# A memory-matching kernel: one wait per pair taken off GpSimd, four head loads and the label loads put on ScalarE's queue, a small matmul group and the last stores moved

## Chip, cores and metric

The kernel runs on one core of a Trainium2 chip. The metric is the device time of one execution in microseconds, as the median over runs.

## What is computed

For each of 16 sequences there is a test feature map of 256 channels by 484 pixels (22 x 22) and there are 30 memory maps of the same shape. Cut to what matters:

```python
tr = tr / sqrt(einsum('bij,bij->bj', tr, tr))[:, None, :]   # every pixel's column to unit length
te = te / sqrt(einsum('bij,bij->bj', te, te))[:, None, :]
sim = einsum('bij,bik->bjk', te, tr)                        # 484 x (30 * 484) per sequence
p = softmax(softmax_temp * sim, axis=3)                     # over the 484 pixels of one memory map
pmt_down = einsum('mnij,mnj->mni', p, labels_down)          # labels, reduced to 22 x 22
pmt = bilinear(pmt_down, (88, 88))
mean, std = mean(pmt, axis=0), std(pmt, axis=0, ddof=1)     # over the 30 maps
return exp(20 / (1 + std ** 2) - 20) * mean + test_scores
```

## The kernel before

The unit of work is a **pair**, one memory map of one sequence: 480 in all, numbered q, with n the sequence, i a block of six pairs (0 to 4) and u the place within it (0 to 5). The program writes out every engine's order by hand, and semaphores tie the orders together.

TensorE scores a pair in four tiles of 121 test pixels (`scores`, L912). Each tile is six matmuls of 484 columns: values are split into a high part `hi` and a remainder `lo`, and the sum is high by high, low by high and high by low, each over two halves of the channels. Six PSUM banks are used in turn. ScalarE takes the exponential of each tile with its row sum (L511), and VectorE multiplies it by the labels and adds up (`weigh`, L765).

Preparing a pair starts long before. SyncE loads its 484 KB into one of 20 slots of `raw_all` (`load`, L319), 22 pairs ahead. ScalarE squares it 18 pairs ahead (`square`, L492) into one of two buffers `sq_all`. GpSimd adds the two channel halves of the squares (`add`, L643) into `own` or `mate`; transfers fold the partitions, and TensorE sums them in short matmuls with one-hot columns (`norm`, L883) once in six pairs, at u = 3 behind tile t = 1. VectorE computes inverse roots in small steps, SyncE stores them to DRAM (`keep_roots`, L335) and spreads each over 128 partitions (`spread`, L354). GpSimd multiplies the raw pair by it (`scale`, L649) into one of three buffers `tsc_all`. ScalarE rounds that to `hi` (L499), and VectorE takes the remainder `lo = tsc - hi` two pairs ahead (`take_rest`, L736), right behind tile 0 of the current pair. The semaphore `rest` counts those remainders.

GpSimd's order for pair q is: wait until `rest` has q + 3, that is until VectorE's remainder of this same slot is done; `add(q + 18)`, which itself waits for the square; `scale(q + 4)`, which itself waits for `rest` at q + 2, the remainder of the slot before, as its buffer comes free then.

Once a sequence the maps go out and come back shifted, GpSimd multiplies them (`pair_up`), VectorE adds up (`sum_up`), and TensorE upsamples in nine short matmuls (`lay_lines`, L927) at i = 2, u = 2, behind all four tiles. ScalarE copies the result out (`even`, L541) at the end of u = 3.

**Head.** SyncE issues the test features, loads 0 to 5, the 512-byte temperature, loads 6 to 9 and the two label loads (L323). ScalarE issues loads 10 and 11 on its own queue behind squares 4 and 5 (L551), and later 12 to 17. The sums of squares 0 to 5 give the first roots; SyncE stores them and waits, then spreads them to the test features and the first pairs. VectorE reduces the labels (`add_labels`) ahead of the copy of the second sums and the scaling of the test features.

**Tail.** The loops stand in two branches (`either`): with or without a guard on the maximum. Behind the branch, SyncE and ScalarE each store two of the four tiles of the last quotients (`keep_quotients`, L257), wait for all four, and issue the shifted loads (`neighbours`, L264 to L268).

Of the kernel before, what the change touches and what calls it, by code (L numbers as in the profile page):

```python
# [14 lines left out]
NMEM, NSEQ, C, WF, HF = 30, 16, 256, 22, 22  # L15
WL, HL = 88, 88
# [4 lines left out]
U = 6  # L21
# [20 lines left out]
REST = 2  # L42
# [4 lines left out]

FIRST = 3 * U
EARLY = 2 * U
NEAR = 10  # L50

FIN = 5
STEPS = 3
# [7 lines left out]
ROUND_DONE = 64  # L61
# [40 lines left out]
def build(nc, x, labels, test_feat, train_feats, temp, c_up, c_along, out):  # L102
    with ExitStack() as ctx:
# [213 lines left out]
        def _(sp):  # L317
# [3 lines left out]
            def labels_of(region, n):  # L321
                for h in range(2):
                    sp.dma_start(region[30 * h:30 * h + NMEM].rearrange("p y r x -> p y (r x)"), lab_v[n, h, :, :, WL:3 * WL]).then_inc(lab_in, 16)  # L323
# [52 lines left out]
            sp.dma_start(tempc[:, :], temp.rearrange("(o t) -> o t", o=1).broadcast_to((P, 1))).then_inc(const_in, 16)  # L376
            for q in range(U, NEAR):
                load(q, q, 0)
            labels_of(lab_first, 0)
            keep_roots(0, 0, 7)  # L380
            sp.wait_ge(rk_out, 64)
            spread_test(0)
# [20 lines left out]
            for q, n, par, i, u in slots():  # L403
# [15 lines left out]
                p = q + (SQUARE - 1)  # L419
# [63 lines left out]
        @block.scalar  # L483
        def _(act):
            def square(q):
                act.wait_ge(tr_in[q % RAW], q // RAW * 16 + 16)

                if q >= FIRST + 2:
                    act.wait_ge(added, q - 1 - FIRST)
                elif q >= 2:  # L490
                    act.wait_ge(rowed, q - 1)
                act.activation(sq[q % 2], raw[q % RAW], ACT.Square).then_inc(squared, 1)  # L492

            def round_up(q, s):

                act.wait_ge(mulled, q + 1)
                if q >= HI:
                    act.wait_ge(scored, q * JT + (SCORED0 - JT * (HI - 1)))
                act.copy(hi[s % HI], tsc[s % TSC]).then_inc(rounded, 1)  # L499

            def column(of, par, s, t):
                return of[:, par, t * NMEM + s % NMEM:t * NMEM + s % NMEM + 1]

            def exps(q, s, par, t, guarded):
                bank = s_bank[(s * JT + t) % BANKS]
                if guarded:
                    act.wait_ge(lowered, q * JT + (t + 1))
                    act.activation(bank, bank, ACT.Exp, bias=lows[:, t:t + 1], accum_out=column(den, par, s, t)).then_inc(exped, 1)
                else:
                    act.wait_ge(scored, q * JT + (SCORED0 + t + 1))  # L510
                    act.activation(bank, bank, ACT.Exp, accum_out=column(den, par, s, t)).then_inc(exped, 1)  # L511

            def square_test(n):
                act.wait_ge(te_in, n * 16 + 16)
                act.activation(te_sc, te_raw, ACT.Square).then_inc(te_squared, 1)

            def heat_test(n):

                act.wait_ge(evened, n + 1)
                act.wait_ge(te_rkb_in, n * 16 + 16)  # L520
                act.wait_ge(const_in, 16)
                act.activation(te_bank, te_rkb[:, :], ACT.Copy, scale=tempc[:, 0:1]).then_inc(te_heated, 1)

            def round_test(n, par):
                act.wait_ge(te_scaled, n * CC + CC)
                act.copy(te_hi[:, par * (CC * PIX):(par + 1) * (CC * PIX)], te_sc.rearrange("p c k -> p (c k)")).then_inc(te_rounded, 1)

            def air(b, x):

                act.wait_ge(own_out[x % HALF], moves(x))  # L530
                act.wait_ge(mate_out[x % HALF], moves(x))
                if x % FOLDS == 0:
                    act.wait_ge(root, b * RSQ)
                else:
                    act.wait_ge(folded, x - FOLD0)
                act.copy(fold_bank, halves[:, x % HALF, :]).then_inc(aired, 1)  # L536

            def even(n):
                act.wait_ge(lined, n + 2)
                act.wait_ge(mixed, n * MIX + MIX)  # L540
                act.copy(lines[:, :, 1:HF + 1], line_bank).then_inc(evened, 1)  # L541

            def certify(n):
                act.wait_ge(inverted, n + 2)
                act.wait_ge(blended, n * 2 + 2)
                act.activation(certain[:, :], inverse[:, :], ACT.Exp, scale=ALPHA, bias=bias[0:WL, 0:1]).then_inc(certified, 1)

            act.sem_inc(evened, 1)
            act.sem_inc(certified, 1)
            def load(q):  # L550
                act.dma_start(raw[q], tr_v[q, 0]).then_inc(tr_in[q], 16)  # L551

            square_test(0)
            for q in range(EARLY):
                square(q)
                if q >= EARLY - 2:
                    load(q + 2)
                elif q >= U - 2 and q < U:
                    load(q + (NEAR - U + 2))
            heat_test(0)  # L560
            act.wait_ge(rkb_in[0], 16)
            act.copy(first_rk, rkb[0][:, :]).then_inc(laid, 1)
            for q in range(EARLY + 2, SQUARE):
                load(q)
            act.wait_ge(te_scaled, CC)
            act.copy(te_hi[:, 0:CC * PIX].rearrange("p (c k) -> p c k", c=CC), te_first).then_inc(te_rounded, 1)
            act.wait_ge(first_scaled, 1)
            act.copy(hi[0], first_pair).then_inc(rounded, 1)  # L568
            round_up(1, 1)
            square(EARLY)  # L570
            round_up(2, 2)
            square(EARLY + 1)

            def sequences(guarded):
                for q, n, par, i, u in slots():
                    if i == 0 and u == 0:
                        act.wait_ge(divided, n * FIN + DIVIDED0)
                    exps(q, q, par, 0, guarded)

                    square(EARLY + 2 + 2 * q if q < 4 else q + SQUARE)  # L580
                    exps(q, q, par, 1, guarded)
                    if q < 4:
                        square(EARLY + 3 + 2 * q)
                    if u < FOLDS and q >= U:
                        air(q // U + 2, (q // U + 2) * FOLDS + u)
                    exps(q, q, par, 2, guarded)
                    round_up(q + ROUND, q + ROUND)
                    exps(q, q, par, 3, guarded)
                    if i == 1 and u == 0:
                        square_test(n + 1)  # L590
                    if i == 2 and u == 3:
                        even(n)
                    if i == 2 and u == 4:
                        heat_test(n + 1)
                    if i == 3 and u == 0:
                        round_test(n + 1, 1 - par)
                    if i == 3 and u == 5:
                        certify(n)

            either(act, sequences)  # L600
            keep_quotients(act, NSEQ, 0, (2, 3))
            act.wait_ge(quot_out, NSEQ * ROUND_DONE + 2 * ROUND_DONE)
            act.wait_ge(paired, NSEQ + 1)
            act.wait_ge(lined, NSEQ + 1)
            for kind in (3, 4):
                neighbours(act, 0, kind)
            even(NSEQ)
            certify(NSEQ)

# [2 lines left out]
        def _(pool):  # L612
# [59 lines left out]
            scale(3, 3, 1)  # L672

            for q, n, par, i, u in slots():

                pool.wait_ge(rest, q + (REST + 1))
                if q >= 4:
                    add(q + SQUARE)
                scale(q + SCALE, q + SCALE, (q + SCALE) // RK + 1)
                if q in (2, 3):  # L680
                    add(EARLY + 2 + 2 * q)
                    add(EARLY + 3 + 2 * q)
                if i == 1 and u == 0:
                    add_test(n + 1)
                if i == 2 and u == 0:
                    pair_up(pool, n)
                if i == 2 and u == 4:
                    mix(pool, n, 0)
                    mix(pool, n, 1)
                if i == 2 and u == 5:  # L690
                    mix(pool, n, 2)
                    mix(pool, n, 3)
                if i == 3 and u == 0:
                    mix(pool, n, 4)
                    gather(pool, n, 0)
                if i == 3 and u in (1, 2):
                    rest_test(n + 1, 1 - par, u - 1)
                if i == 3 and u == 3:
                    gather(pool, n, 1)
                    gather(pool, n, 2)  # L700
                if i == 4 and u == 1:
                    finish_map(pool, n)
# [168 lines left out]
        def _(pe):  # L871
# [72 lines left out]
            for q, n, par, i, u in slots():  # L944
                if i == 0 and u == 0:
                    pe.wait_ge(te_rounded, n + 1)
                for t in range(JT):
# [4 lines left out]
                        row(sq[p % 2], n_third, p % U).then_inc(rowed, 1)  # L952
                    if u == FOLDS and t == 1 and q >= U:
                        norm(q // U + 2, (q // U + 2) * FOLDS, n + 1 if i == 1 else None)
                if i == 2 and u == 2:
                    lay_lines(n)

            lay_lines(NSEQ)

# [17 lines left out]
```

## Time and profile before

| what | value |
|---|---|
| runs shown | 3: median 2681.79 us, 2680.69 to 2682.07 |
| the profiled execution's own time | 2680.27 us |
| its span | 2678.5 us, 47455 instructions |
| granted TensorE clock, mean | 0.992 |
| TensorE, VectorE, ScalarE, GpSimd busy | 98%, 84%, 83%, 70% |
| DMA | 608.86 MB, mean 227 GB/s |

PE is TensorE's matmuls and PEld its loads of the stationary tile; DVE, ACT, POOL and SP are VectorE, ScalarE, GpSimd and SyncE. A busy share is over the whole span. The chain that ended last is followed back from the last instruction, at each step to what released it. The sum of the prediction is made against the profiled execution, whose own time is 1.77 us above its span and 1.52 us below the median.

### The profile page before, as it was taken

The numbers are of one execution on the slowest core, as the hardware profiler recorded it, in microseconds if no ns is written. First come the engines' busy times: TensorE is split into PE (matmuls) and PEld (weight loads), VectorE is DVE, ScalarE is ACT, GpSimd is POOL, SyncE is SP. The second block draws the span as 40 slices with busy tenths as digits, with TensorE's granted clock in tenths as the row PEclk, the third lists the DMA queues.
The fourth block names the chain that finished last, engine by engine and source line by source line (L and its number), as shares of the span: only waits on it lengthen the run. The fifth ranks groups of instructions, "written<-read, shape, count | busy, mean of one in ns | idle before, by whom it ended". The sixth has DMA issues, their size and how long they took to land.

```text
span 2678.5 us, 47455 instructions
## 1 busy us (share of the span) xinstructions
PE 2635.7 (98%) x14154; PEld 2155.1 (80%) x14154; DVE 2262.1 (84%) x5665; ACT 2224.5 (83%) x5145; POOL 1867.9 (70%) x1219
## 2 busy tenths in 40 slices
PE   6999999999999999999999999999999999999996
PEld 4888888888888888888888888888888888888885
DVE  4988888888888888888888888888888888888887
ACT  6888888888888888888888888888888888888885
POOL 3776766767677677676767667676676766767675
PEclk8999999999999999999999999999999999999998
DMA  9999999899999999999999999998999999999997
GB/s 290 221 229 225 224 231 233 220 226 228 230 221 228 228 222 237 228 221 228 225 233 226 222 226 231 229 228 223 230 222 229 232 226 223 225 231 232 221 228 180
DMA packets 303742, 608.86 MB, mean 227 GB/s; under 512 B 52392, under 2 KB 233360, under 8 KB 303481
## 3 DMA queue, kind: packets, MB, share of 16 engines
q1 hardware_dynamic: 301943, 601.58, 92.9%
q10 hardware_dynamic: 1538, 4.22, 0.4%
q8 instruction: 112, 1.84, 0.3%
q14 instruction: 149, 1.22, 0.2%
HBM read 513.17 MB, written 3.52 MB: 193 GB/s over the span
## 4 chain that ended last, share of the span: by engine, by line
PE 97%; DVE 1%; DMA 1%; ACT 1%; issue 1%; SPq 0%; POOL 0%; ACTq 0%
PE banks L912 94%; PE banks L883 2%; DMA raw_all<-L_conv_train_feats 0%; DVE banks L765 0%; ACT banks L511 0%; PE banks L927 0%; DVE lo_all L736 0%; DMA rkd<-rk_rows 0%; DMA rkb<-rkd 0%; PE banks L893 0%; ACT hi_all L499 0%; DMA other<-quotd 0%; ACT sq_all L492 0%; POOL tsc_all L649 0%; SPq L319 0%
## 5 line engine op out<-in xcount | busy, mean ns | idle before, releaser
L765 DVE CUSTOM_DVE_ANT_0 banks<-banks,labb 121x484 f32<-121x484 f32 x1920 | 1269.3, 666 | 369.5 <-ACT banks L511 338.0
L511 ACT ACTIVATE banks<-banks 121x484 f32<-121x484 f32 x1920 | 1076.7, 561 | 401.1 <-PE banks L912 397.0
L912 PE MATMUL banks<-hi_all,te_hi 128*121 128x484 f32 x3840 | 1164.7, 384 | 6.4 <-ACT hi_all L568 6.4
L912 PE MATMUL banks<-hi_all,te_lo 128*121 128x484 f32 x3840 | 1155.2, 382 | 0.0
L912 PE MATMUL banks<-lo_all,te_hi 128*121 128x484 f32 x3840 | 1154.5, 382 | 0.0
L649 POOL TENSOR_TENSOR tsc_all<-raw_all,rkb 128x968 f32<-128x968 f32 x483 | 1103.4, 2285 | 63.8 <-DMA rkb<-rkd 54.0
L912 PEld LDWEIGHTS banks<-hi_all,te_hi 128*121 128x121 f32 x3840 | 692.0, 182 | 159.6 <-issue 19.7
L912 PEld LDWEIGHTS banks<-lo_all,te_hi 128*121 128x121 f32 x3840 | 700.2, 182 | 144.3
L912 PEld LDWEIGHTS banks<-hi_all,te_lo 128*121 128x121 f32 x3840 | 699.7, 182 | 143.9
L736 DVE TENSOR_TENSOR lo_all<-tsc_all,hi_all 128x968 fp32r<-128x968 f32 x481 | 614.9, 1278 | 0.1
L643 POOL TENSOR_TENSOR own<-sq_all 128x484 f32<-128x484 f32 x240 | 295.9, 1233 | 392.1 <-DVE lo_all L736 392.1
L643 POOL TENSOR_TENSOR mate<-sq_all 128x484 f32<-128x484 f32 x240 | 296.0, 1233 | 332.2 <-DVE lo_all L736 329.7
L492 ACT ACTIVATE sq_all<-raw_all 128x968 f32<-128x968 f32 x498 | 499.5, 1003 | 15.6 <-DMA raw_all<-L_conv_train_feats 7.7
L499 ACT CAST hi_all<-tsc_all 128x968 fp32r<-128x968 f32 x482 | 478.6, 993 | 1.4 <-POOL tsc_all L649 1.3
L511 ACT ACTIVATION_READ_ACCUMULATOR banks<-banks 121x1 f32 x1920 | 363.9, 190 | 0.0
L765 DVE DVE_READ_ACCUMULATOR2_ANT num<- 121x1 f32 x1920 | 267.7, 139 | 0.0
L741 DVE TENSOR_TENSOR own<-banks,own 128x484 f32<-128x484 f32 x237 | 154.9, 654 | 0.0
L536 ACT COPY banks<-halves 128x484 f32<-128x484 f32 x237 | 132.9, 561 | 8.2 <-issue 7.9
L727 DVE SCALAR_TENSOR_TENSOR banks<-banks,root_r 128x121 f32<-128x121 f32 x246 | 79.3, 322 | 0.2
L725 DVE TENSOR_TENSOR banks<-banks,root_r 128x121 f32<-128x121 f32 x246 | 73.6, 299 | 3.0
L883 PEld LDWEIGHTS banks<-own,hots 128*32 128x32 f32 x1896 | 45.1, 109 | 27.5 <-issue 26.1
L883 PE MATMUL banks<-own,hots 128*32 128x121 f32 x1896 | 65.4, 271 | 0.3 <-DVE own L741 0.3
(75 smaller groups left out, 548.8 us busy)
## 6 DMA issues: line engine op xcount, KB each, us to landing
raw_all<-L_conv_train_feats SPq DMA_DIRECT2D x494, 484.0 KB, 8.6
rkb<-rkd SPq DMA_DIRECT2D x485, 242.0 KB, 6.5
labb<-labd SPq DMA_DIRECT2D x482, 228.8 KB
halves<-own SPq DMA_DIRECT2D x240, 121.0 KB, 8.2
halves<-mate SPq DMA_DIRECT2D x239, 121.0 KB, 9.3
own<-mate SPq DMA_DIRECT2D x239, 121.0 KB, 5.7
te_both<-L_conv_test_feat SPq DMA_DIRECT2D x17, 484.0 KB, 10.3
te_both<-L_conv_train_labels SPq DMA_DIRECT2D x32, 226.9 KB, 8.0
```

Of the source, the lines that this page charges most:

```text
L492: act.activation(sq[q % 2], raw[q % RAW], ACT.Square).then_inc(squared, 1)
L499: act.copy(hi[s % HI], tsc[s % TSC]).then_inc(rounded, 1)
L511: act.activation(bank, bank, ACT.Exp, accum_out=column(den, par, s, t)).then_inc(exped, 1)
L536: act.copy(fold_bank, halves[:, x % HALF, :]).then_inc(aired, 1)
L643: pool.tensor_tensor(to, sq[s % 2][:, 0, :], sq[s % 2][:, 1, :], ALU.add).then_inc(added, 1)
L649: pool.tensor_tensor(tsc[s % TSC], raw[s % RAW], rkb[s % RK][:, :].rearrange("p (o k) -> p o k", o=1).broadcast_to((P, CC, PIX)), ALU.mult ...
L727: dve.scalar_tensor_tensor(out=n_z, in0=n_y, scalar=-0.5, in1=root_r[:, :], op0=ALU.mult, op1=ALU.mult).then_inc(root, 1)
L736: dve.tensor_tensor(lo[s % LO], tsc[s % TSC], hi[s % HI].bitcast(F32), ALU.subtract).then_inc(rest, 1)
L741: dve.tensor_tensor(own[:, x % OWN, :], fold_bank, own[:, x % OWN, :], ALU.add).then_inc(folded, 1)
L765: dve.tensor_tensor_reduce(out=s_bank[(s * JT + t) % BANKS], in0=s_bank[(s * JT + t) % BANKS], in1=labb[s % LAB][:, :], scale=1.0, scalar=0.0,
L883: mm = pe.matmul(n_bank[32 * g:32 * g + 32, 0:JP], hots[:, 31 - U:63 - U] if r == FOLDS else hots2[:, 30 - 2 * r:62 - 2 * r], te_ss[:, at] ...
L912: mm = pe.matmul(s_bank[(s * JT + t) % BANKS], te_part(te, par, c, t), part[:, c, :], start=(k == 0), stop=(k == 5))
```

## The change

GpSimd's wait on `rest` at each pair goes; those in `scale` stay. `lay_lines(n)` moves from behind pair (i = 2, u = 2) to behind `norm` in pair (i = 2, u = 3), behind tile 1. In the head, loads 8 and 9 go from SyncE's queue to ScalarE's: loads 8 to 11 are issued there behind squares 2 to 5. The two label loads go there too, behind squares 4 and 5. In the tail, ScalarE's stores of quotients, its waits and its shifted loads go into the branch, ahead of the jump out of it.

```diff
-NEAR = 10
+NEAR = 8
@@ block.sync
             for q in range(U, NEAR):
                 load(q, q, 0)
-            labels_of(lab_first, 0)
             keep_roots(0, 0, 7)
@@ block.scalar
                 if q >= EARLY - 2:
                     load(q + 2)
-                elif q >= U - 2 and q < U:
-                    load(q + (NEAR - U + 2))
+                elif q >= 2 and q < U:
+                    load(q + (NEAR - 2))
+                if q >= U - 2 and q < U:
+                    h = q - (U - 2)
+                    act.dma_start(lab_first[30 * h:30 * h + NMEM].rearrange("p y r x -> p y (r x)"),
+                                  lab_v[0, h, :, :, WL:3 * WL]).then_inc(lab_in, 16)
@@ end of sequences(guarded), then behind the branch
+                keep_quotients(act, NSEQ, 0, (2, 3))
+                act.wait_ge(quot_out, NSEQ * ROUND_DONE + 2 * ROUND_DONE)
+                act.wait_ge(paired, NSEQ + 1)
+                act.wait_ge(lined, NSEQ + 1)
+                for kind in (3, 4):
+                    neighbours(act, 0, kind)
             either(act, sequences)
-            keep_quotients(act, NSEQ, 0, (2, 3))
-            act.wait_ge(quot_out, NSEQ * ROUND_DONE + 2 * ROUND_DONE)
-            act.wait_ge(paired, NSEQ + 1)
-            act.wait_ge(lined, NSEQ + 1)
-            for kind in (3, 4):
-                neighbours(act, 0, kind)
@@ block.gpsimd
             for q, n, par, i, u in slots():
-                pool.wait_ge(rest, q + (REST + 1))
                 if q >= 4:
                     add(q + SQUARE)
@@ block.tensor
                     if u == FOLDS and t == 1 and q >= U:
                         norm(q // U + 2, (q // U + 2) * FOLDS, n + 1 if i == 1 else None)
-                if i == 2 and u == 2:
-                    lay_lines(n)
+                        if i == 2:
+                            lay_lines(n)
```

## Rows read from the trace of the kernel before

**Rows 1.** Page, part 4: the chain that ended last, by line

```profile
PE banks L912 94%; PE banks L883 2%; DMA raw_all<-L_conv_train_feats 0%; DVE banks L765 0%; ACT banks L511 0%; PE banks L927 0%; DVE lo_all L736 0%; DMA rkd<-rk_rows 0%; DMA rkb<-rkd 0%; PE banks L893 0%; ACT hi_all L499 0%; DMA other<-quotd 0%; ACT sq_all L492 0%; POOL tsc_all L649 0%; SPq L319 0%
```

**Rows 2.** Busy time by stretch: us, PE, PEld, DVE, ACT, POOL busy, clock, DMA share, GB/s

```profile
11.00:13.00 2.00, 1.43 (x32) 0.73 (x24) 0.00 (x0) 1.82 (x2) 0.00 (x0) 1.00 0.28 95
33.18:2656.50 2623.32, 2622.99 (x13927) 2146.97 (x13928) 2245.25 (x5620) 2205.27 (x5123) 1860.97 (x1202) 1.00 0.94 228
```

**Rows 3.** Who waited for whom, whole span: us in total, times, longest us

```profile
POOL own L643 <- DVE lo_all L736: 392.1, 205, 3.1
...
POOL mate L643 <- DVE lo_all L736: 329.7, 216, 2.7
...
PEld banks L912 <- DVE num L765: 3.2, 17, 0.2
```

**Rows 4.** Groups of instructions (page, part 5)

```profile
L649 POOL TENSOR_TENSOR tsc_all<-raw_all,rkb 128x968 f32<-128x968 f32 x483 | 1103.4, 2285 | 63.8 <-DMA rkb<-rkd 54.0
...
L736 DVE TENSOR_TENSOR lo_all<-tsc_all,hi_all 128x968 fp32r<-128x968 f32 x481 | 614.9, 1278 | 0.1
```

**Rows 5.** Timeline around two pairs: start us, us, what

```profile
1006.95 2.27 POOL L649 TENSOR_TENSOR tsc_all<-raw_all,rkb 128x968 f32<-128x968 f32 x1
...
1008.17 2.07 DVE L736 TENSOR_TENSOR lo_all<-tsc_all,hi_all 128x968 fp32r<-128x968 f32 x1
...
1012.80 1.00 ACT L492 ACTIVATE sq_all<-raw_all 128x968 f32<-128x968 f32 x1
...
1013.66 1.16 DVE L736 TENSOR_TENSOR lo_all<-tsc_all,hi_all 128x968 fp32r<-128x968 f32 x1
```

**Rows 6.** Timeline of TensorE's loads of stationary tiles (PEld), within one sequence

```profile
876.29 0.57 PEld L883 LDWEIGHTS banks<-own,hots 128*32 128x32 f32 x24 [0.35 <-issue]
...
908.84 0.57 PEld L883 LDWEIGHTS banks<-own,hots 128*32 128x32 f32 x24 [0.35 <-issue]
909.38 0.23 PEld L883 LDWEIGHTS banks<-te_ss,hots 128*32 128x32 f32 x8
...
938.97 0.21 PEld L927 LDWEIGHTS banks<-gram,up 110*32 110x32 f32 x12 [0.34 <-issue]
...
939.30 0.28 PEld L912 LDWEIGHTS banks<-hi_all,te_hi 128*121 128x121 f32 x2
...
942.12 0.57 PEld L883 LDWEIGHTS banks<-own,hots 128*32 128x32 f32 x24 [0.33 <-issue]
942.88 0.29 PEld L912 LDWEIGHTS banks<-hi_all,te_hi 128*121 128x121 f32 x2 [0.19 <-issue]
```

**Rows 7.** Chain in order of time, head: start us, us, what

```profile
3.85 8.20 DMA raw_all<-L_conv_train_feats
...
18.40 5.43 DMA rkd<-rk_rows
...
24.23 4.86 DMA rkb<-rkd
```

**Rows 8.** Timeline, head: square 2, and the first load issued on ScalarE's queue

```profile
8.29 1.01 ACT L492 ACTIVATE sq_all<-raw_all 128x968 f32<-128x968 f32 x1 [0.17 <-DMA raw_all<-L_conv_train_feats]
...
10.88 0.39 ACTq L551 DMA_DIRECT2D raw_all<-L_conv_train_feats  x1
```

**Rows 9.** DMA view from 11 to 15 us: all packets, then the one queue that had any (SyncE's)

```profile
DMA packets 440, 1.04 MB, mean 260 GB/s; under 512 B 172, under 2 KB 172, under 8 KB 440
...
q1 hardware_dynamic: 440, 1.04, 65.9%
```

**Rows 10.** Chain in order of time, tail: start us, us, what

```profile
2657.76 5.46 issue
...
2663.83 1.45 DMA quotd<-quot
...
2667.27 3.13 DMA other<-quotd
```

**Rows 11.** Timeline, tail: SyncE's two stores of the last quotients

```profile
2661.01 0.69 SPq L257 DMA_DIRECT2D quotd<-quot  x2
```

## Prediction

> **What bounds the kernel now.** I read the page first, then the stretches, then the waits. The chain that ended last runs 94% over TensorE's score matmuls, L912 [rows 1]. By stretch it is sharper: from the first score to the last, 33.18 to 2656.5, TensorE works 2622.99 of 2623.32 us, while VectorE, ScalarE and GpSimd work 2245, 2205 and 1861 [rows 2]. TensorE waited for VectorE 17 times, 3.2 us in all [rows 3]. So the program is a head of 33.2 us, a TensorE loop of 2623 us and a tail of 22.0 us (2678.5 - 2656.5). An edit counts only if it shortens head or tail, takes TensorE time out of the loop, or disturbs so much that TensorE waits.
>
> **The wait on GpSimd.** GpSimd waits for the remainder 205 times before adds into own and 216 times before adds into mate, 721.8 us in all [rows 3]. All of that idle time is off the chain, so its removal brings nothing by itself. What it does is to let the add start beside `take_rest`. The two do not overlap: take_rest, 1.16 us alone at 1013.66, took 2.07 at 1008.17, where the scale that began at 1006.95 ran 2.27 us, until 1009.22; take_rest ended 1.02 us behind that [rows 5]. Whichever begins first goes on, and the other stands still. The mean take_rest is 1278 ns [rows 4] against that 1.16 alone, so VectorE loses (1.278 - 1.16) x 481 = 57 us this way today, hidden. After the change the order of each pair is a race. The square ends at 1012.80 + 1.00 = 1013.80, and take_rest began at 1013.66 [rows 5]: VectorE wins by 0.14 us, the add then stands until take_rest is done and starts where it starts now. Only where VectorE is late, as in the pair of 1008.17, held up by an overrunning scale, does the add go first; it is half a scale in size, 1.2 us. VectorE's idle time in the loop is 2623 - 2245 = 378 us [rows 2], 0.79 us a pair: less than one lost add, so a late pair can pass lateness on to the next; but it would take 378 / 1.2 = 315 lost pairs of 480 to fill it. TensorE uses six banks in turn at 2623 / 1920 = 1.37 us a tile, so a bank has 8.2 us for scores, exponential and weighing. Each of the three keeps pace with the tiles, so takes 1.37 us at most, and some 4 us are left for lateness. Bounds: nothing at best, 1 us on each of 16 sequences, 16 us, at worst short of saturation. I take +0.3 us, near nothing, by the 3.2 us of waits in rows 3.
>
> The Trainium skill has this as a rule (SBUF — State Buffer, Who interferes with whom): a VectorE instruction with two SBUF inputs contends with a GpSimd instruction that reads SBUF, and the loser fully blocks. The trace agrees, by the 2.07 us above. Taken for every pair it would be the slow rival below; taken only where VectorE is late it changes my sum by the 0.3.
>
> **Lines behind the sums.** TensorE leaves the 121-column tiles twice in a sequence's third block. Between the sums at 876.29 and 908.84 lie 32.55 us; between 908.84 and 942.12 lie 33.28 [rows 6]. The 0.73 more holds the eight test loads at 909.38 (0.2) and the lines: 0.53 us a sequence. Of that, the loads idle 0.34 us before the lines begin [rows 6], a change-over that the sums pay too (0.33 at 942.12). The lines themselves take from 938.97 to 939.30. The sums' way back has 0.19 us idle, the lines' only 0.06. Placed behind the sums, the lines need no change-over: at best they cost 0.14 and save 0.39 a sequence. Against it, the waits of lay_lines are then taken in while TensorE runs tiny matmuls instead of long ones, which can cost as much as is saved: at worst 0.05 a sequence is lost. Sixteen times: 6.2 saved to 0.8 lost. I take 0.14 saved, 2.2 us, nearer the lower end, since nothing in the trace shows two such groups back to back with waits between.
>
> **The head.** The chain there is load 5 (landed at 12.05), squares, roots, their store (18.40, 5.43 us until landed), the spreads (4.86) [rows 7], test features, and the first score at 33.18 [rows 2]. The 3 KB store is slow because loads 6 to 9 and the labels stand in front of it on SyncE's queue. Now only 6 and 7 do. A small store on a quiet queue lands in 1.45 us [rows 10]. So the store gives between 0 and 4.0 us. It won't be quiet: loads 8 to 11 and the labels move the same bytes on the same 16 engines. I take 2.4. Load 5 may be later: ScalarE now issues load 8 behind square 2, which begins at 8.29 [rows 8], so at about 8.4. Before, a load issued there at 10.88 [rows 8] moved nothing until 15: SyncE's queue carried all 440 packets from 11 to 15 [rows 9]. With the same delay of 4 us load 8 starts at 12.4, behind load 5 and inside the stretch from 11 to 13 where the DMA share is only 0.28 [rows 2]. I take 0.3 us for that, and 0.3 more for the spreads, beside which loads 12 and 13 now come earlier. The label issues (2 us of queue time) lie behind squares 4 and 5, where ScalarE waits for loads anyway. Sum: 1.8 saved, bounds 1.5 lost to 4 saved.
>
> The Trainium skill says that each DMA engine takes packets from its queues in turn (DMA: Bandwidth & Descriptors, Queues, rings and completion order). If load 8 shared from about 9.4 on, load 5's remaining 2.65 us would take up to twice that and the head would save nothing; rows 9 show no such sharing within 4 us of the issue.
>
> **The tail.** ScalarE's stores wait for the jump: 5.46 us of "issue" from 2657.76, then the last store lands at 2663.83 + 1.45 = 2665.28 [rows 10]. The quotients were there at 2661.01, when SyncE issued its two [rows 11]. Issued then, ScalarE's stores land with SyncE's, which queue behind the last loads; I read these as in place at about 2664. Saved: 0.7 to 2.2, I take 1.3. The jump moves behind ScalarE's shifted loads, into the 3.13 us in which they land [rows 10], plus 2.4 us until the copy of the lines; at 5.46 us it just fits.
>
> **Sum:** +0.3 - 2.2 - 1.8 - 1.3 = -5.0 us. 2680.27 - 5.0 = 2675.3 for the profiled execution; the median lies 1.5 above it, so 2676.8.
>
> **Rivals.** A measurement of this kernel can tell about 0.2%, 5.4 us, from no change. *All three gains near their upper ends:* 4 + 6.2 + 2.2 = 12.4 at most; half-way from my 5.0 to it is 8.7, so 2673.1. For it: loop waits of TensorE are nil, so every saved change-over counts. Against it: the queues stay full. Chance 0.40 that the sum passes 5.4. *GpSimd wins the race* (the slower side): each lost add delays take_rest by 1.2 us, the next pair is late again, and the scale behind it (2.29 us [rows 4]) blocks too. It decides once over 315 pairs are lost. If all are lost, VectorE works 2245 + 480 x 1.2 - 57 = 2764 in the loop, and the time is 2682 + 141 = 2823; if it only lasts through blocks where VectorE has other work, TensorE waits perhaps 1 us twice a sequence, 32 us, less the other 5.3: 2708. For it: the 57 us of today, and slack below one add. Against it: the 0.14 us lead, and the 4 us of banks. Chance 0.10. *The change moves waits only:* the DMA engines are the head's bound, the waits eat the lines' gain, and only the tail's 1.3 is left: 2680.5. It belongs to "same". With my own sum, 0.50.
>
> **Range.** 2671.5 to 2684: the bounds' likely part below, and above it lost gains with a few us of waits; the lock-up at 2708 stays outside.
>
> **What would show it.** Right: take_rest's mean stays under 1.4 us and GpSimd's wait for it turns into longer adds; TensorE's first score at about 31.4; the steps between the sums near 33.1 instead of 33.28; no idle of 0.34 before the lines; ScalarE's last stores at about 2661 less the shift; loop without TensorE waits. Wrong: take_rest over 2 us in most pairs, or TensorE waiting for VectorE by tens of us; load 5 landing behind 13; a first score at 33 or later; the idle moved in between sums and lines.

## The result and the profile after

The changed kernel takes 2772.85 us (median of 4 runs, 2753.21 to 2784.89) against 2681.93 us before: ratio 1.033, 95% interval 1.0301 to 1.0359. The forecast was 2676.8 us, 2671.5 to 2684, with 0.10 for slower: wrong in sign and by 96 us. The profiled execution took 2784.89 us, its span is 2783.1 us. Its runs also scatter over 32 us, where those of before scatter over 3.5.

I read it in the same order as before. The loop first, as busy time by stretch, with the columns of [rows 2]:

```profile
33.71:2761.20 2727.49, 2652.10 (x13927) 2173.78 (x13928) 2417.85 (x5620) 2205.30 (x5123) 2146.70 (x1201) 0.99 0.91 219
```

The loop is 104.2 us longer than in [rows 2] (2623.3). Head and tail hardly moved. TensorE, which had worked 2622.99 of 2623.32 us, now stands still for 75.4, and its own busy time is 29 us longer for the same matmuls. VectorE is busy 173 us more but still idle for 310: it is not the bound. Who waited for whom (us in total, times, longest):

```profile
POOL own L647 <- ACT sq_all L491: 348.3, 182, 8.1
...
POOL mate L647 <- ACT sq_all L491: 167.4, 183, 2.2
...
PE banks L885 <- DVE own L743: 74.7, 33, 3.4
```

GpSimd no longer waits for VectorE but for the square, as the edit says (compare [rows 3]). The third row is new: 33 times TensorE stands still in front of the short sums (L885), because VectorE's fold (L743) is not done: 74.7 of the 75.4 us. By block, some 34 us stand in front of the sums of block 0 (15 waits), 24 in block 2 (10) and 15 in block 4 (6), the rest in block 1. These are the groups of VectorE that grew most (busy us, mean ns):

```profile
L738 DVE TENSOR_TENSOR lo_all<-tsc_all,hi_all 128x968 fp32r<-128x968 f32 x481 | 741.0, 1540 | 0.0
...
L791 DVE TENSOR_TENSOR quot<-quot 121x120 f32<-121x120 f32 x17 | 32.2, 1895 | 0.6
...
L789 DVE TENSOR_SCALAR quot<-dsum 121x4 f32<-121x4 f32 x17 | 20.6, 1213 | 0.6
```

take_rest grew from 1278 ns [rows 4] to 1540, 126 us in all. Two tiny instructions of `finish`, 172 and 283 ns before, now take 1213 and 1895. Here is one `finish`, which stands in block 0, and what follows, in order of time (start us, us):

```profile
897.62 1.23 POOL L647 TENSOR_TENSOR own<-sq_all 128x484 f32<-128x484 f32 x1 [1.03 <-ACT sq_all L491]
897.65 1.22 DVE L789 TENSOR_SCALAR quot<-dsum 121x4 f32<-121x4 f32 x1
...
898.81 2.28 POOL L653 TENSOR_TENSOR tsc_all<-raw_all,rkb 128x968 f32<-128x968 f32 x1
898.91 2.31 DVE L791 TENSOR_TENSOR quot<-quot 121x120 f32<-121x120 f32 x1
...
901.73 1.15 DVE L738 TENSOR_TENSOR lo_all<-tsc_all,hi_all 128x968 fp32r<-128x968 f32 x1
...
904.01 0.65 DVE L743 TENSOR_TENSOR own<-banks,own 128x484 f32<-128x484 f32 x1
...
904.71 0.57 PEld L885 LDWEIGHTS banks<-own,hots 128*32 128x32 f32 x24 [2.61 <-DVE own L743]
```

GpSimd's add begins 0.03 us ahead of L789, and L789 ends with it; the scale begins 0.10 us ahead of L791, and L791 ends 0.13 us behind it. So four numbers a row cost the time of an add, and 120 numbers that of a scale: 1.05 + 2.03 us. The fold of the same pair comes that much later, and TensorE waits for it. In the kernel before the same place looked like this (the sums that follow are those at 876.29 in [rows 6]):

```profile
871.50 0.17 DVE L787 TENSOR_SCALAR quot<-dsum 121x4 f32<-121x4 f32 x1
871.71 0.28 DVE L789 TENSOR_TENSOR quot<-quot 121x120 f32<-121x120 f32 x1
872.49 1.16 DVE L736 TENSOR_TENSOR lo_all<-tsc_all,hi_all 128x968 fp32r<-128x968 f32 x1
873.73 1.24 POOL L643 TENSOR_TENSOR own<-sq_all 128x484 f32<-128x484 f32 x1 [3.05 <-DVE lo_all L736]
874.77 0.65 DVE L741 TENSOR_TENSOR own<-banks,own 128x484 f32<-128x484 f32 x1
```

The 3.05 us for which GpSimd stood still there kept it off VectorE's way through `finish`. The fold ended at 874.77 + 0.65 = 875.42, only 0.87 us ahead of the sums; the trace has the same 0.87 us in all 15 sequences that have sums in block 0 (the first has none).

In blocks 2 and 4 it is mostly take_rest itself that grows. This is the second pair of block 2 (place 1) in one sequence of the changed kernel:

```profile
791.20 1.62 POOL L274 TENSOR_TENSOR prods<-one,other 110x660 f32<-110x660 f32 x1
...
792.03 5.26 DVE L738 TENSOR_TENSOR lo_all<-tsc_all,hi_all 128x968 fp32r<-128x968 f32 x1
792.77 1.25 POOL L647 TENSOR_TENSOR mate<-sq_all 128x484 f32<-128x484 f32 x1
793.96 2.31 POOL L653 TENSOR_TENSOR tsc_all<-raw_all,rkb 128x968 f32<-128x968 f32 x1
...
804.51 0.83 PE L885 MATMUL banks<-own,hots 128*32 128x121 f32 x24 [2.09 <-DVE own L743]
```

take_rest stands behind three GpSimd instructions one after the other, `pair_up`'s product, the add and the scale, until 796.27, and ends 1.02 us later. With the wait in place the add could not follow the product before take_rest was done. At this place take_rest takes 4.30 us in the mean of the 16 sequences, 1.93 before; in the third pair of block 4 (place 2) 3.02, 1.42 before. So its growth is not spread over all pairs. Its shortest, median and longest time, in ns, are:

```profile
L738 DVE TENSOR_TENSOR lo_all<-tsc_all,hi_all x481: 1152/1164/5277, 34.9 to 2759.2; 128x968 fp32r<-128x968 f32 x161
```

The median was 1161 before and the longest 2620; 99 of the 481 take over 2 us now, 24 did before.

The Trainium skill (SBUF — State Buffer, Who interferes with whom) names a tensor_scalar too as able to enter a two-port mode and so to contend with GpSimd, beside the instruction with two SBUF inputs; L789 and L791 agree with it, by 1213 and 1895 ns.

The stretches around such a wait show the rest of the loss (columns as in [rows 2]):

```profile
896.00:901.00 5.00, 5.00 (x24) 4.19 (x23) 4.86 (x7) 4.72 (x11) 3.97 (x3) 1.00 1.05 291
901.00:904.70 3.70, 1.51 (x7) 0.91 (x5) 3.70 (x10) 2.15 (x5) 1.91 (x3) 1.00 0.83 263
...
906.10:909.50 3.40, 3.40 (x10) 2.68 (x9) 2.58 (x5) 1.55 (x3) 0.19 (x1) 0.50 1.05 257
909.50:912.90 3.40, 3.40 (x17) 2.82 (x16) 1.72 (x6) 2.31 (x6) 0.00 (x0) 1.00 0.95 261
```

After TensorE idled for 2.2 us and had worked again for 1.4, the granted clock was 0.50 (the 1.2 GHz level) for 3.4 us: 10 matmuls instead of 17. Over the whole loop the trace has 75 us at that level, in 19 stretches behind such waits. 75.4 idle + 75 / 2 = 113 us, less the 6 us that the lines save (e6), is 107; measured 104 (2727.49 - 2623.32).

### The profile page after: what moved, and what is told of

It reads as the page before. It is cut to its first block, busy times and chain, and to the rows that moved or that the text cites. A ratio compares the mean times of both kernels' runs of the same rounds, so it can differ in the third digit from the quotient of the medians.

```text
span 2783.1 us, 47214 instructions
## 1 busy us (share of the span) xinstructions
PE 2664.9 (96%) x14154; PEld 2181.9 (78%) x14154; DVE 2434.7 (87%) x5665; ACT 2224.6 (80%) x5145; POOL 2154.8 (77%) x1219
## 4 chain that ended last, share of the span: by engine, by line
PE 85%; DVE 8%; issue 4%; ACT 2%; DMA 1%; SPq 0%; ACTq 0%; DVEq 0%
PE banks L914 82%; DVE banks L767 3%; PE banks L885 3%; DVE lo_all L738 1%; DVE own L743 1%; ACT banks L510 1%; DVE quot L789 1%; ACT hi_all L498 1%; DVE num L767 0%; DVE rden L781 0%; DMA halves<-mate 0%; DVE quot L784 0%; DMA raw_all<-L_conv_train_feats 0%; DVE gram L796 0%; DMA labb<-labd 0%
## 5 line engine op out<-in xcount | busy, mean ns | idle before, releaser
L653 POOL TENSOR_TENSOR tsc_all<-raw_all,rkb 128x968 f32<-128x968 f32 x483 | 1169.1, 2421 | 79.8 <-DMA rkb<-rkd 76.0
L914 PEld LDWEIGHTS banks<-hi_all,te_hi 128*121 128x121 f32 x3840 | 699.8, 184 | 162.4 <-issue 15.4
L914 PEld LDWEIGHTS banks<-hi_all,te_lo 128*121 128x121 f32 x3840 | 706.8, 184 | 146.2
L738 DVE TENSOR_TENSOR lo_all<-tsc_all,hi_all 128x968 fp32r<-128x968 f32 x481 | 741.0, 1540 | 0.0
L647 POOL TENSOR_TENSOR own<-sq_all 128x484 f32<-128x484 f32 x240 | 434.7, 1811 | 349.4 <-ACT sq_all L491 348.3
L647 POOL TENSOR_TENSOR mate<-sq_all 128x484 f32<-128x484 f32 x240 | 425.9, 1774 | 176.4 <-ACT sq_all L491 167.4
L743 DVE TENSOR_TENSOR own<-banks,own 128x484 f32<-128x484 f32 x237 | 155.0, 654 | 0.0
L885 PE MATMUL banks<-own,hots 128*32 128x121 f32 x1896 | 70.1, 284 | 74.7 <-DVE own L743 74.7
L885 PEld LDWEIGHTS banks<-own,hots 128*32 128x32 f32 x1896 | 48.1, 114 | 104.4 <-DVE own L743 88.7
```

The costliest lines, as they stand in the source:

```text
L647: pool.tensor_tensor(to, sq[s % 2][:, 0, :], sq[s % 2][:, 1, :], ALU.add).then_inc(added, 1)
L653: pool.tensor_tensor(tsc[s % TSC], raw[s % RAW], rkb[s % RK][:, :].rearrange("p (o k) -> p o k", o=1).broadcast_to((P, CC, PIX)), ALU.mult ...
L738: dve.tensor_tensor(lo[s % LO], tsc[s % TSC], hi[s % HI].bitcast(F32), ALU.subtract).then_inc(rest, 1)
L743: dve.tensor_tensor(own[:, x % OWN, :], fold_bank, own[:, x % OWN, :], ALU.add).then_inc(folded, 1)
L885: mm = pe.matmul(n_bank[32 * g:32 * g + 32, 0:JP], hots[:, 31 - U:63 - U] if r == FOLDS else hots2[:, 30 - 2 * r:62 - 2 * r], te_ss[:, at] ...
L914: mm = pe.matmul(s_bank[(s * JT + t) % BANKS], te_part(te, par, c, t), part[:, c, :], start=(k == 0), stop=(k == 5))
```

## The experiments

The chip's runs of the kernel before gave medians of 2681.57 to 2682.11 us in the three groups; each ratio is against those of its own group.

**e1: only the wait put back.**

```diff
             for q, n, par, i, u in slots():
+                pool.wait_ge(rest, q + (REST + 1))
                 if q >= 4:
```

> The changed kernel with the per-pair wait of GpSimd put back, the other three edits kept. Theory A (the removed wait alone makes the loss: GpSimd's adds and scales now stand beside VectorE's end-of-sequence work, VectorE comes late to the fold in front of the sums, TensorE waits there and its clock drops): all of the loss goes, 2676 us, since the lines behind the sums save 16 x 0.34 = 5 us and head and tail give about nothing (first score at 33.7 instead of 33.2 us, tail 0.2 us shorter). Theory B (the lines or the new transfers make part of the loss): over 2690.

2675.74 us, ratio 0.9977 (0.9967 to 0.9986). Putting the wait back takes 97 us off (2772.85 - 2675.74), more than the whole loss of 91, and the rest of the change is a small gain. TensorE's loop:

```profile
34.28:2652.80 2618.52, 2617.30 (x13927) 2148.94 (x13928) 2244.72 (x5620) 2205.42 (x5123) 1859.25 (x1201) 1.00 0.95 228
```

It is 4.8 us shorter than before, with the clock at 1.00. Theory A stands, B falls.

**e2: only the wait taken out of the kernel before.**

```diff
             for q, n, par, i, u in slots():
-
-                pool.wait_ge(rest, q + (REST + 1))
                 if q >= 4:
```

> The kernel before with only GpSimd's per-pair wait taken out. Theory A: 2760 to 2790 us, as the whole change or about 5 us more, and TensorE waiting for VectorE's fold in front of the sums some 30 times by 2 to 4 us. Theory B: under 2740.

2762.63 us, ratio 1.0287 (1.0269 to 1.0305), with 62.0 us of waiting for the fold:

```profile
PE banks L882 <- DVE own L740: 62.0, 35, 3.3
PE banks L926 <- DVE gram L793: 25.2, 13, 17.0
```

So the wait alone makes 81 us of loss, and taken out beside the other three edits 97. The runs of the two kernels overlap (2751.92 to 2772.24 and 2753.21 to 2784.89); whether the lines behind the sums make a late fold dearer stays open. The second row shows another meeting point: with the lines at their old place TensorE waits there too, for `sum_up`, 12 times by 0.65 to 0.89 us, of which it idled 0.34 before; the wait of 17.0 is the tail. In the changed kernel only the wait in the tail is left.

**e3: the wait at three pairs of 30.**

```diff
+                if (i, u) in ((0, 2), (2, 2), (4, 1)):
+                    pool.wait_ge(rest, q + (REST + 1))
                 if q >= 4:
```

> The changed kernel with the wait put back at only 3 of 30 pairs: behind VectorE's finish (block 0, place 2), behind its sum_up (block 2, place 2) and behind its label reduction (block 4, place 1). Theory A: nearly all of the loss goes, 2676 to 2690 us, with the two small finish instructions back at 0.17 and 0.28 us. Theory C (the race of the add with take_rest at ordinary pairs is what loads VectorE until it is the bound, as the slow rival of the prediction has it): 27 of 30 pairs still race, so over 2750.

2694.52 us, ratio 1.0043 (1.0028 to 1.0059), a little outside the 2676 to 2690 expected. Three waits of 30 win back 78 of the 97 us. The two small instructions are back:

```profile
L793 DVE TENSOR_TENSOR quot<-quot 121x120 f32<-121x120 f32 x17 | 4.8, 284 | 0.6
...
L791 DVE TENSOR_SCALAR quot<-dsum 121x4 f32<-121x4 f32 x17 | 2.9, 172 | 0.6
```

take_rest is still long, 1487 ns in the mean. What is left of the loss is 18.4 us of shorter waits for the fold, with no stretch at half clock inside the loop; take_rest is the only group of VectorE that is still much longer than before:

```profile
PE banks L887 <- DVE own L745: 18.4, 14, 1.7
```

Theory C falls: with 27 of 30 pairs racing, the program loses 19 us against e1, not 97.

**e4: the wait for the weighing in front of take_rest.**

```diff
             for q, n, par, i, u in slots():
+                pool.wait_ge(summed, q * JT + (SUMMED0 + 1))
                 if q >= 4:
```

> The changed kernel with GpSimd waiting at each pair for VectorE's first weighing of that pair, one instruction ahead of take_rest, so that the add still races with take_rest at every pair but no longer stands beside what VectorE does ahead of that weighing. Theory A: 2676 to 2690 us. Theory C: over 2740, as every take_rest is still raced. A third reading, that GpSimd only wins the race because it is a full pair early: near 2680 with take_rest's mean under 1.4 us.

2688.87 us, ratio 1.0026 (1.0015 to 1.0038). Every add may still race with take_rest (mean 1394 ns, between 1280 in e1 and 1540), yet 84 of 97 us are back. The waits for the fold that are left:

```profile
PE banks L886 <- DVE own L744: 16.3, 12, 1.5
```

Of these, 11 stand in block 2, behind the place where take_rest is held up by up to three GpSimd instructions (4.17 us in the mean here); block 0 has none. So e4 clears what VectorE does between two pairs, and what it still loses against e1, 13 us, stands in block 2. The third reading, with its 1.4 us and some 2680, is not excluded by this run: the mean fits it, the time lies 9 us over it.

**e5: the sums one tile later, the wait still off.**

```diff
-                    if u == FOLDS and t == 1 and q >= U:
+                    if u == FOLDS and t == 2 and q >= U:
```

> The changed kernel, wait still off, with TensorE's sums (and the lines with them) one tile later: behind tile 2 instead of tile 1 of place 3. VectorE's work and the race stay as they are. Theory A (the loss reaches TensorE only where the sums wait for VectorE's late fold, and long waits also drop the clock): each of the some 34 waits gets 1.3 us shorter, many fall under 2 us, behind which e3 and e4 show no drop of the clock, so 2772 - 34 x 1.3 - some 20 to 30 of clock = 2695 to 2725. Theory C (VectorE is the bound over the whole loop): no change, over 2755.

2708.73 us, ratio 1.0108 (1.0092 to 1.0123): 64 us back, though VectorE is as loaded as ever (busy 2441 us over the whole span, 2435 in the changed kernel; take_rest 1613 ns). The waits are as many but half as long:

```profile
PE banks L885 <- DVE own L743: 31.6, 33, 1.9
```

And there is 3.4 us at half clock in the whole loop instead of 75. So in the changed kernel the loss goes through that one meeting point, and long waits cost more than their length.

**e6, e7, e8: the other three edits alone, on the kernel before.** Their diffs are those of the change.

> The kernel before with only the lines moved behind the sums. In the changed kernel's trace sums and lines together take TensorE's loads 1.47 us where the sums alone take 1.28, so 0.19 instead of 0.53: 0.34 x 16 = 5.4 us saved, 2676.6. If the lines' own waits ate the gain, 2682.

2676.78 us, ratio 0.9983 (0.9974 to 0.9992). From the first to the last score load the loop is 2617.2 us instead of 2623.2, so 0.38 us a sequence. TensorE's stationary loads in one sequence (start us, us):

```profile
940.03 0.57 PEld L883 LDWEIGHTS banks<-own,hots 128*32 128x32 f32 x24 [0.62 <-DVE own L741]
940.58 0.28 PEld L927 LDWEIGHTS banks<-gram,up 110*32 110x32 f32 x12
940.78 0.15 PEld L927 LDWEIGHTS banks<-one,up 110*32 110x32 f32 x6
```

The lines follow the sums without the idle 0.34 us of [rows 6].

> The kernel before with only the head's edit (loads 8 to 11 and labels on ScalarE's queue). From the changed kernel's trace: the store of the first roots still takes 5.75 us, first score at 33.7 instead of 33.2 us: 0 to 1 us slower, 2682.5. By the prediction's step it would be 1.8 us faster.

2680.43 us, ratio 0.9996 (0.9987 to 1.0005): no difference. First score at 33.6 us; the chain of its head, for [rows 7]:

```profile
3.35 7.51 DMA raw_all<-L_conv_train_feats
...
18.63 5.95 DMA rkd<-rk_rows
```

The store of the first roots takes 5.95 us instead of 5.43, though two loads and the labels no longer stand ahead of it on its queue. In the runs with the old head, e2, e6, e8 and e9, it took 4.53 to 5.63 us and the first score came at 34.3, 33.7, 35.2 and 35.5 us; in all runs with the new head the store took 4.68 to 6.63 us. The head scatters by more than the edit could bring.

> The kernel before with only the tail's edit (ScalarE's last stores and loads ahead of the jump). From the changed kernel's trace: the last store leaves ScalarE 0.65 us behind the quotients but lands 3.09 us later, so 0.2 us saved, 2681.7. By the prediction's step 1.3 us saved, 2680.6.

2681.99 us, ratio 1.0000 (0.9991 to 1.0009). The changed kernel's tail shows why, in the chain in order of time (for [rows 10]):

```profile
2765.82 0.61 ACTq L257
...
2766.47 3.09 DMA quotd<-quot
```

The jump's 5.46 us are gone from the chain, but the store issued 2.2 us earlier takes 3.09 instead of 1.45 us to land (3.27 in e8's own trace). That the last loads still in the queues hold it up is argued, not tried.

**e9: VectorE late by itself, wait in place, on the kernel before.** One instruction more; its result is read by nothing.

```diff
                     if i == 0 and u == 1:
                         finish(n, 1 - par)
+                        dve.wait_ge(spending, n)
+                        dve.reciprocal(spent[:, :, :], ones[:, :].rearrange("p (o k) -> p o k", o=1).broadcast_to((WL, 5, GX * UPS))).then_inc(spending, 1)
```

> The kernel before, wait in place, with one more VectorE instruction behind finish once a sequence: a reciprocal of a constant tile of 460 elements into a tile that nothing reads, some 3 us. It holds no race with GpSimd, but makes VectorE as late there as the two stretched finish instructions do in the changed kernel (1.05 + 2.03 us). Theory A (what counts is how late the fold in front of the sums is): TensorE waits 16 times, at the sums of block 0 alone, by the 3 us less the lead of about 0.9 us that the fold has there, so 2.1 us each, with some 1.7 us of half clock behind each where the clock drops as it does in the changed kernel: 2682 + 16 x (2.1 to 3.8) = 2715 to 2743. If VectorE's idle time in the following pairs took it up, 2682.

2737.54 us, ratio 1.0205 (1.0186 to 1.0223). The instruction takes 3016 ns, and TensorE waits exactly once a sequence:

```profile
PE banks L887 <- DVE own L743: 30.9, 16, 2.0
```

16 x 3.0 us put on an engine with 378 us idle cost 54 us of loop: 30.9 of waiting and 47.8 at half clock, of which half is lost, 23.9. No race is needed: take_rest (1268 ns) and the two small instructions (172 and 284 ns) are as before. The lateness at that place is enough, and in the changed kernel the collisions are what makes VectorE late.

**e10: the wait at one pair of 30.**

```diff
+                if (i, u) == (0, 2):
+                    pool.wait_ge(rest, q + (REST + 1))
                 if q >= 4:
```

> The changed kernel with the wait put back at one pair of 30, behind finish (block 0, place 2). Theory A: the two finish instructions are back at 0.17 and 0.28 us and the waits of TensorE at the sums of block 0 go, with their clock drops, 16 of the some 34; those of blocks 2 and 4 stay: between e3 and the changed kernel, 2705 to 2735.

2723.41 us, ratio 1.0147 (1.0128 to 1.0167). One wait of 30 wins back 49 us. The waits for the fold that are left:

```profile
PE banks L887 <- DVE own L745: 34.0, 15, 2.7
```

None is in block 0, all are in blocks 2 and 4. They and 44.4 us at half clock give 34.0 + 22.2 = 56.2; its loop, first to last score load, is 54.0 us longer than e1's (2672.4 to 2618.4).

## Why the prediction was wrong

**The step that failed is the wait on GpSimd**, forecast at +0.3 us with 16 us as the worst; it costs 81 alone and 97 in the changed kernel. Its mechanism was named rightly: one instruction runs, the other stands. The price was wrong in three places.

First, the lateness that VectorE may have was read from the six score banks, 4 us. The tightest meeting point is another: in block 0 the third fold ends 0.87 us ahead of the sums that read it. A wait that just doesn't happen leaves no row, so the end of the one and the start of the other had to be compared. The waits list of the kernel before did have a hint, for other blocks, which the count of 17 waits left out:

```profile
PEld banks L883 <- DVE own L741: 1.4, 3, 0.7
```

e5 and e9 show that this point is what counts.

Second, only take_rest was looked at as what GpSimd could run into. VectorE's work at the end of a sequence stands in the same stretch, and for a tiny instruction the price is the other engine's whole add or scale. e10 shows it: behind `finish` alone stands half of the loss. And a lost race was priced at one add, 1.2 us, and the scale behind it; beside `pair_up` three GpSimd instructions went first, 4.1 us for one take_rest.

Third, a wait of TensorE was priced at its length. Behind 19 of the waits came a stretch at the 1.2 GHz level, of 3.4 us as a rule, and half of each is lost.

**The 0.14 us race** at ordinary pairs went as forecast where VectorE was on time: half of all take_rests took 1164 ns or less. But the mean of 1540 ns is over the 1.4 that the prediction set as its sign, by the pairs at which VectorE or GpSimd has other work. What is left when three of those are kept clear costs 19 us (e3), not 0.3.

**The slow rival** had the right sign and engine, but the wrong place: it asked for VectorE to be filled (over 315 lost adds), and its milder form for 32 us of waits. VectorE was never filled, and 97 us were lost. A chance of 0.10 was too low for a mechanism whose slack had been measured at one meeting point only.

**Lines behind the sums:** forecast 2.2 us saved within -0.8 to 6.2; measured 6.0 in the loop (e6). The upper end held: the waits of lay_lines cost nothing there. The size was wrong by a factor of more than two.

**Head:** forecast 1.8 us saved; e7 shows no difference. The square of load 5 began at 12.27 instead of 12.07, a delay of 0.2 us where 0.3 was forecast; but the chain has the first label issue in front of it (11.25, 0.92 us on ScalarE's queue), which the prediction had as hidden, and not load 8. Load 8, issued at 8.45, moved its first packet between 12 and 13 us, near the forecast 12.4. That the root store would land 2.4 us sooner was wrong: it took as long as before, within its scatter. That the loads on the other queue hold it up is argued, not tried.

**Tail:** forecast 1.3 us saved, measured nothing (e8). In e8's trace the shifted loads are issued 4.0 us behind the quotients, before 4.3: the transfers' landing takes back most of what the earlier issue gives.

## What to carry to other kernels

A wait that costs its engine 722 us of idle time can be what keeps two engines from colliding; before it goes, list everything that both engines do in the stretch that opens up, the small instructions too, and how many instructions in a row the other engine can then issue. Slack is the least over all meeting points, and a point with 0.9 us left shows in no list of waits: compare the end of each producer with the start of its reader. Where a change has parts that touch different stages, time them apart; here one part lost 97 us and another gained 5 (e1 and e6 are both faster than the kernel before).

## What the runs showed of the hardware

A VectorE instruction of 172 ns took the 1213 ns of GpSimd's add, and the next one, of 283 ns, up to 2.3 us for the scale: two in a row each lost to the next GpSimd instruction. One take_rest was held behind three GpSimd instructions in a row, 5.26 us for 1.16: it did not get its turn in between. And TensorE's clock: in e9, with 30.9 us of waits in 16 pieces, 47.8 us of the loop ran at 0.50; in e5, with 31.6 us in 33 pieces, 3.4 us did. The same idle time cost 54 us of loop there (against the kernel before) and 34 here (against e1).
